# Weights prepared in two parts in the head, a second engine for XL of group 0, and 24 groups kept on the chip

### What does this kernel compute?

```python
# layer 0
v = gn(x)                                  # group norm, 32 groups of 2 channels
y = conv3x3(v, conv_w) + conv_b            # 64 -> 192 channels
f, i, h_tilde = split(y)                   # 64 channels each
diff = f - i
# minimal gated recurrence over the 64 steps of each sequence, from h0:
h = sigmoid(diff) * h + sigmoid(-diff) * g(h_tilde)     # g(z) = z + 0.5 if z >= 0 else sigmoid(z)
x = x + h
# layer 1: masked batch norm, training mode, over all 256 images
u = gn(x)
m = (u.sum(channels) != 0)                 # pixels that count
inv = 1 / sqrt(var of u over the pixels of m, per channel + 1e-3)   # padding counted at pixel (0, 0)
out = x + where(m, u * inv, u)
```

### What does the change do?

It touches the head and the tail.

- Head, transfers: the three weight transfers go first, two from SyncE and one from ScalarE. Of group 0, tile 0 and the separate copy of tile 1 (XA) come next, one image half from each of the two queues; tile 1 inside X comes after them under a semaphore of its own, for which the addition of h in group 0 waits. The identity table is issued by ScalarE with its own semaphore.
- Head, VectorE: subtraction, absolute maximum and exponent of the weights come ahead of the statistics of group 0; scaling and splitting stay behind them.
- Head, TensorE: six matmuls of 512 columns, whose results nobody reads, between the transposes and the wait for the laid weights.
- Head, XL of group 0: tile 1 is subtracted by VectorE, behind the copies of the weights; tile 0 stays on GpSimd.
- Head, ScalarE: in step 0 the gates of group 0, first half, come ahead of the rounding of group 1 to XH.
- Tail: EARLY goes from 11 to 12, so 24 groups are kept and 40 are fetched in the ring. The twelfth buffer is a new tile, `spare`, in which the mask rows MK and the table `counting` now lie; its fetch waits for the last mask spread and for the end of TensorE's run of idle matmuls, which goes from 17 to 13.

```diff
-FIRST, EARLY = 6, 11
+FIRST, EARLY = 6, 12
...
-        counting = sb("counting", [128, D_END], f16)
+        spare = sb("spare", [128, TILES, PX])
+        spare16 = spare[:, :, :].rearrange("p k x -> p (k x)").bitcast(f16)
+        counting = spare16[:, 2 * HALF:2 * HALF + D_END]
...
-        MK = sb("MK", [128, 2, HALF], f16)
+        MK = spare16[:, 0:2 * HALF].rearrange("p (n x) -> p n x", n=2)
...
@@ SyncE
-            load(At(None, 0))
-
             taps = CH * TAPS
-            sp.dma_start(once, table[:, 0:C_STAY]).then_inc(s["weights_in"], 16)
             sp.dma_start(X[0:CH, WT, 0:taps], w_v[0:CH, :]).then_inc(s["weights_in"], 16)
             sp.dma_start(X[0:CH, WT + 1, 0:taps], w_v[CH:2 * CH, :]).then_inc(s["weights_in"], 16)
-            sp.dma_start(X[CH:128, WT, 0:taps], w_v[2 * CH:3 * CH, :]).then_inc(s["weights_in"], 16)
+            sp.dma_start(X[rows_of(0), 0, :], x_v[0, 0]).then_inc(loaded[0], 16)
+            sp.dma_start(XA[rows_of(0), 0, :], x_v[2, 0]).then_inc(loaded[0], 16)
+            for half in range(2):
+                sp.dma_start(X[rows_of(half), 1, :], x_v[3 - half, 0]).then_inc(s["second_tile_in"], 16)
...
-            for n in range(9, 11):
-                sp.wait_ge(s["sq_done"], NT - TILES * (10 - n))
+            sp.wait_ge(s["last_spread"], 2 * TILES)
+            sp.wait_ge(s["pe_idle"], 1)
+            fetch_early(9)
+            for n in range(10, 12):
+                sp.wait_ge(s["sq_done"], NT - TILES * (11 - n))
                 fetch_early(n)
...
@@ TensorE
             last.then_inc(s["transposed"], 1)
+            for n in range(6):
+                mm(conv[:, 2, 0:HALF], ident16[:, :], split[:, 0:HALF], start=True, stop=True)
             pe.wait_ge(s["weights_laid"], 1)
...
-            run_on(17, conv[:, 1, 0:HALF])
+            run_on(13, conv[:, 1, 0:HALF]).then_inc(s["pe_idle"], 1)
...
@@ ScalarE
             def step(g):
                 hidden(g + -1, 1)
-                high(g + 1, 0)
-                high(g + 1, 1)
+                begins = g.i is None and g.plus == 0
+                if not begins:
+                    high(g + 1, 0)
+                    high(g + 1, 1)
                 squares(g + -3, 0)
                 squares(g + -3, 1)
                 forget(g, 0)
                 hidden(g, 0)
+                if begins:
+                    high(g + 1, 0)
+                    high(g + 1, 1)
                 forget(g, 1)
...
+            act.dma_start(X[CH:128, WT, 0:taps], w_v[2 * CH:3 * CH, :]).then_inc(s["weights_in"], 16)
+            act.dma_start(X[rows_of(1), 0, :], x_v[1, 0]).then_inc(loaded[0], 16)
+            act.dma_start(XA[rows_of(1), 0, :], x_v[3, 0]).then_inc(loaded[0], 16)
+            act.dma_start(once, table[:, 0:C_STAY]).then_inc(s["ident_in"], 16)
             act.wait_ge(s["zeroed"], 1)
...
@@ GpSimd: low() leaves out tile 1 of group 0; add_h() of group 0 waits for second_tile_in
...
@@ VectorE
             dve.wait_ge(s["zeroed"], 1)
-            step(At(None, -2))
-
             taps = CH * TAPS
-            dve.wait_ge(s["weights_in"], 64)
-            v.tensor_copy(ident16[:, :], once[:, C_IDENT:C_IDENT + 128])
+            dve.wait_ge(s["weights_in"], 48)
             w = X[:, WT, 0:taps]
             then(v.tensor_tensor(X[0:CH, WT, 0:taps], X[0:CH, WT, 0:taps], X[0:CH, WT + 1, 0:taps], ALU.subtract))
             then(v.tensor_reduce(small[:, 2:3], w, AX, ALU.max, apply_absolute_value=True))
...
+            step(At(None, -2))
+            dve.wait_ge(s["ident_in"], 16)
+            v.tensor_copy(ident16[:, :], once[:, C_IDENT:C_IDENT + 128])
             v.tensor_scalar(own[:, 0:1], small[:, 3:4], 1.0 / (WSCALE * XSCALE), None, ALU.mult)
...
             last.then_inc(s["weights_laid"], 1)
+            dve.wait_ge(s["xh_ready"], TILES)
+            v.tensor_tensor(XL[:, 1, :], XN[:, 1, :], XH[:, 1, :], ALU.subtract).then_inc(s["xl_ready"], 1)
             step(At(None, -1))
```

More of the change, by code:

```diff
@@ L200, in preact_kernel @@
             counts_ready counts_out fold folded pow_in pow_out coef_ready
-            spread_in weights_laid own_ready both_in state_laid bc2_done gain_ready t_done first_fixed tail last_spread out0_ready out1_ready""".split()
+            spread_in weights_laid own_ready both_in state_laid bc2_done gain_ready t_done first_fixed tail last_spread pe_idle second_tile_in ident_in out0_ready out1_ready""".split()
         s = {n: sem(n) for n in names}
@@ L242, in early_group @@
             return (whole(XN[:, :, :]), whole(XA[:, :, :]), flat(XH), flat(XL), flat(MB), whole(Tc[:, :, :]),
-                    whole(H[:, :, :]), whole(F[:, :, :]), whole(S[:, :, :]),
+                    whole(H[:, :, :]), whole(F[:, :, :]), whole(S[:, :, :]), whole(spare[:, :, :]),
                     whole(Y[:, 0:TILES, :]), whole(Y[:, TILES:2 * TILES, :]))[n]
@@ L558, in run_on @@
                 for _ in range(n):
-                    mm(bank, ident16[:, :], counting[:, 0:HALF], start=True, stop=True)
+                    last = mm(bank, ident16[:, :], counting[:, 0:HALF], start=True, stop=True)
+                return last
             run_on(12, stat)
@@ L605, in normal @@
                 wait(act, s["r_ready"], (g + -2).value(1, 3))
-                wait(act, s["xl_ready"], g.value(TILES, k - TILES + 1))
+                begins = g.i is None and g.plus == 1
+                wait(act, s["xl_ready"], TILES if begins else g.value(TILES, k - TILES + 1))
                 nc.scalar.activation(XN[:, k, :], raw_tile(g, k), ACT.Identity, scale=norm[:, 1, k:k + 1],
@@ L675, in step @@
                 normal(g + 2, 1)
+            taps = CH * TAPS
+            act.dma_start(X[CH:128, WT, 0:taps], w_v[2 * CH:3 * CH, :]).then_inc(s["weights_in"], 16)
+            act.dma_start(X[rows_of(1), 0, :], x_v[1, 0]).then_inc(loaded[0], 16)
+            act.dma_start(XA[rows_of(1), 0, :], x_v[3, 0]).then_inc(loaded[0], 16)
+            act.dma_start(once, table[:, 0:C_STAY]).then_inc(s["ident_in"], 16)
             act.wait_ge(s["zeroed"], 1)
@@ L733, in low @@
             def low(g, k):
-                if not g.exists():
+                if not g.exists() or (k == 1 and g.i is None and g.plus == 0):
                     return
@@ L745, in add_h @@
                 wait(pool, s["h_ready"], g.value(2, h + 1))
+                if g.i is None and g.plus == 0:
+                    pool.wait_ge(s["second_tile_in"], 32)
                 at = x_pixels(g, h)
```

### What does the profiler show before the change?

The page is one execution under the profiler, slowest core; times in us unless marked ns, Lnnn a source line. Parts: engine busy times, 40 slices in busy tenths (PEclk is TensorE's granted clock), DMA queues, the critical chain, the costliest instruction groups (busy, mean ns, idle before and its releaser), DMA issues.

```text
span 1862.2 us, 65784 instructions
## 1 busy us (share of the span) xinstructions
PE 1686.2 (91%) x28528; PEld 850.1 (46%) x28528; DVE 1635.9 (88%) x2762; ACT 1201.0 (64%) x1221; POOL 813.0 (44%) x533
## 2 busy tenths in 40 slices
PE   5999999999999999999999999999999999666530
PEld 2555555555555555555555555555555554000000
DVE  5799999999999999999999999999999988999860
ACT  3566666666666666666666666666666664999860
POOL 3555555555555555555555555555555552000000
PEclk9999999999999999999999999999999999555555
DMA  8355555445544444455555544445444416999999
GB/s 177 93 139 138 138 138 134 118 133 133 138 131 133 131 132 129 137 138 138 138 138 137 136 124 130 130 136 146 93 93 93 93 26 228 344 423 423 423 422 380
DMA packets 99317, 316.72 MB, mean 170 GB/s; under 512 B 11072, under 2 KB 44224, under 8 KB 85760
## 3 DMA queue, kind: packets, MB, share of 16 engines
q1 hardware_dynamic: 99072, 312.88, 55.4%
HBM read 190.68 MB, written 122.16 MB: 168 GB/s over the span
## 4 chain that ended last, share of the span: by engine, by line
PE 82%; ACT 8%; DMA 4%; issue 1%; DVE 1%; POOL 0%; SPq 0%; POOLq 0%; DVEq 0%
PE conv L497 79%; ACT conv L707 5%; PE conv L509 3%; DMA X<-x_dram 2%; DMA out_dram<-X 2%; ACT X L715 1%; DMA XA<-in_x 0%; DVE X L1051 0%; POOL X L747 0%; ACT Y L715 0%; DVE wst L975 0%; PE conv L539 0%; ACT Tc L715 0%; ACT XL L715 0%; ACT F L715 0%
## 5 line engine op out<-in xcount | busy, mean ns | idle before, releaser
L497 PE MATMUL conv<-XH,wst 64*64 64x496 f16 (+3 forms) x18432 | 1034.6, 373 | 2.6 <-DVE wst L975 2.6
L497 PEld LDWEIGHTS conv<-XH,wst 64*64 64x64 f16 x18432 | 541.7, 107 | 474.0 <-issue 53.6
L747 POOL TENSOR_TENSOR X<-X,H 128x1024 f32<-128x1024 f32 x127 | 357.6, 2816 | 657.1 <-DVE H L897 657.1
L497 PE MATMUL conv<-XL,wst 64*64 64x496 f16 (+3 forms) x9216 | 534.2, 373 | 0.6 <-issue 0.4
L497 PEld LDWEIGHTS conv<-XL,wst 64*64 64x64 f16 x9216 | 274.0, 107 | 216.9 <-issue 3.3
L641 ACT ACTIVATE S<-conv,both 128x1024 f32<-128x1024 f32 x127 | 153.0, 1204 | 291.5 <-PE conv L497 290.7
L624 ACT ACTIVATE F<-conv,both 128x1024 f32<-128x1024 f32 x128 | 154.2, 1205 | 261.9 <-PE conv L497 261.9
L918 DVE SCALAR_TENSOR_TENSOR Y<-MB,Y 128x1024 f32<-128x1024 f16 x124 | 278.8, 2285 | 0.0
L738 POOL TENSOR_TENSOR XL<-XN,XH 128x1024 f16<-128x1024 f32 x128 | 270.7, 2137 | 6.9 <-ACT XH L616 6.9
L587 PE MATMUL conv<-MA,wst 32*128 32x512 f16 x256 | 129.6, 608 | 93.3 <-DVE X L1051 56.8
L892 DVE TENSOR_TENSOR Tc<-Tc,S 128x1024 f32<-128x1024 f32 x127 | 155.6, 1225 | 56.5 <-ACT Tc L642 56.0
(11 more groups left out here) (143 smaller groups left out, 1112.3 us busy)
## 6 DMA issues: line engine op xcount, KB each, us to landing
X<-in_x SPq DMA_DIRECT2D x128, 512.0 KB, 6.4
x_dram<-X SPq DMA_DIRECT2D x52, 1024.0 KB, 5.9
out_dram<-X SPq DMA_DIRECT2D x72, 512.0 KB, 16.2
XA<-in_x SPq DMA_DIRECT2D x128, 256.0 KB, 7.3
MB<-mask_dram SPq DMA_DIRECT2D x124, 256.0 KB, 4.0
X<-x_dram SPq DMA_DIRECT2D x24, 1024.0 KB, 17.3
Y<-x_dram SPq DMA_DIRECT2D x4, 1024.0 KB, 12.1
out_dram<-Y SPq DMA_DIRECT2D x8, 512.0 KB, 17.2
```

Source lines behind the costliest of these rows:

```text
L497: last = mm(to, wst[rows_of(from_half), TAPS * wpart + tap, outs], source, start=(n == 0), stop=(n == len(PASSES) - 1))
L747: nc.gpsimd.tensor_tensor(at, at, pixels(H, h), ALU.add).then_inc(s["x1_ready"], 1)
```

### What were the times without the change?

| | |
|---|---|
| median of 3 executions | 1864.09 us (1862.7 to 1864.31) |
| profiled execution, its time | 1864.01 us |
| profiled execution, its span | 1862.2 us |
| mean granted TensorE clock | 0.925 |
| PE busy | 1686.2 us (91%) |
| DVE busy | 1635.9 us (88%) |
| ACT busy | 1201.0 us (64%) |
| POOL busy | 813.0 us (44%) |
| DMA, whole span | 316.72 MB, mean 170 GB/s |

### Faster or slower?

Run time stayed within half a per cent, down by 0.25%.

The whole change took 1858.78 us (median of 10 runs, 1857.82 to 1863.34) where the kernel before took 1863.34 us beside it: 4.6 us less, a ratio of 0.9975 with a 95% interval of 0.9967 to 0.9984. The profiled execution has a span of 1857.0 us against 1862.2 us. The forecast was 1857.0 us, 7.1 us less than the time before as first given.

The account below looks back on a forecast made before the run. TensorE was taken to bound the kernel from 23.86 to about 1560 us, transfers at 420 GB/s from about 1600 us. Head -4.5 us and tail -2.6 us sum to -7.1 us: 1857.0 us, 8 in 10 between 1853.5 and 1861.0.

Parts of the forecast that it names:

- 4.5 us and 2.6 us: Whole kernel: the forecast's gains for the head, 4.5 us, and for the tail, 2.6 us.
- The weights' first steps come off the path, and the images land sooner: Head: weights' subtraction, maximum and exponent run while images are on their way, 1.86 us; last image tile lands 0.6 us sooner.
- The six wide matmuls bring the clock: Head, between transposes and convolution: wide multiplications keep TensorE active, winning back 2.3 us of a 2.84 us lower-clock excess.
- TensorE waits for nothing, so whatever starts it earlier moves the end one for one: From the first convolution at 23.86 us to about 1560 us: an earlier TensorE start shortens the whole time equally.
- 0.3 us charged for closeness: Head: 0.3 us deducted from the gain because other engines' work comes close to making the earlier-started TensorE wait.
- the 4.8 us forecast: Head: TensorE's expected lead from sooner images (0.6 us), weights' steps off the path (1.86 us) and the clock (2.3 us).
- VectorE's share of XL and ScalarE's new order keep the earlier start from ending in a wait: Head: half of XL on VectorE and ScalarE's sigmoid ahead of group 1's rounding avoid waits, with 0.3 us charged.
- One fetch less in the full stretch: Tail: one 1.05 MB fetch leaves the 420 GB/s stretch for a 359 GB/s one; 2.3 us of 2.5 us gained.
- 0.3 us from fewer idle matmuls: Tail: four idle matmuls less may start the drain 0.3 us sooner.

### Why was the prediction right in its direction, and 2.5 us too large?

The outcome, 4.6 us less (1858.8 us where 1857.0 us were forecast), has two causes that add up. The changed head alone took 3.5 us off: TensorE begins the convolution about 3 us earlier, at the full clock from its first matmul, and keeps part of that lead through a first pass in which it is busy throughout. The changed tail alone took 1.2 us off (ratio 0.9991, interval to 1.0): one fetch of 1.05 MB less in the stretch in which the transfers are full at 422 GB/s. The forecast had 4.5 us and 2.6 us.

1. **The weights' first steps come off the path, and the images land sooner (forecast 2.5 us).** Right. The subtraction, maximum and exponent end at 8.2 us, the images land in time for statistics at 9.89 us, and the convolution starts at 20.84 us where it was 23.86 us: 3.0 us. The six kernels profiled with this head started it between 20.45 and 21.93 us, 21.2 us on average, the two with the old head at 23.48 and 23.86 us: 2.4 us between the averages.

2. **The six wide matmuls bring the clock (forecast 2.3 us).** Right, and shown by an experiment: without them the first 72 of the convolution took 6.1 us again, not 4.0 us. That kernel had a ratio of 0.9983 to the one before where the whole change has 0.9975, 1.5 us, which the runs don't separate, as the intervals overlap. The profile of before, from which the term was taken, had an expensive case: 6.4 us for those 72, an excess of 2.4 us (the forecast has 2.84 us, since it added the durations of two groups that overlap). With the same old head in front of the new tail they took 5.3 us. The Trainium skill, page "TensorE: Matmul & The Clock Gate", Part 1, says that the number of matmuls at the lower clock differs between runs of one kernel; these two traces agree, with 2.4 and 1.3 us of excess over the 4.0 us.

3. **"TensorE waits for nothing, so whatever starts it earlier moves the end one for one", with 0.3 us charged for closeness.** This is the step that failed. Of 5.4 us of lead at the convolution's 73rd matmul, 4.5 us were left at the 182nd, 4.0 us behind the first channel sums and 3.1 us at the end of the first pass: 2.3 us lost, not 0.3 us. By luck the lead itself was larger than the 4.8 us forecast, which hid 0.6 us of the miss. That it waited for nothing before was true of a schedule that stood 5 us later; what the others do in the first 70 us didn't move with it.

   - *1.0 us at 30.6 us: TensorE's own instructions came late.* The profile names no releaser ("issue"). But queue 8 of the transfers, marked "instruction", brings 223 packets of 16 KB in the whole program, one to every 128 of TensorE's 28,530 matmuls with their weight loads. The stops without a releaser agree with that: all that idled TensorE for over 0.15 us in the first pass lie, in all eight profiles, whole multiples of 127.7 matmuls apart. The queue, kernel after:

```profile
q8 instruction: 223, 3.65, 0.9%
```

   The first of them started at 28.9 us and landed at 30.2 us, when the image loads of groups 1 and 2 had nearly run dry; TensorE stopped ahead of its 224th matmul from 30.6 to 31.5 us. Before, the packet landed at 33.4 us and TensorE came to that matmul at 36.2 us. With the load of group 2 held back by 9 us the packet started at 24.5 us, and the stop was gone, with 5.0 us of lead at the convolution's 200th matmul. That shows this cause. It didn't make the kernel faster (ratio 0.9976), since the late load cost as much further on.

   - *0.4 to 0.5 us at 68 us: the first channel sums wait for Y, the image behind the second norm.* Y of group 0 needs the statistics of that norm, which needs the second half of its recurrence. That half moved forward by only 2.2 us, since ScalarE does it behind the normalisation of group 2, and this waited for GpSimd. The timeline of ScalarE, kernel after:

```profile
35.88 2.00 ACT L625 ACTIVATE XH<-XN 128x1024 f16<-128x1024 f32 x2
39.41 1.21 ACT L633 ACTIVATE F<-conv,both 128x1024 f32<-128x1024 f32 x1 [1.52 <-PE conv L502]
45.06 1.24 ACT L616 ACTIVATE XN<-X,norm 128x1024 f32<-128x1024 f32 x1 [4.44 <-POOL norm L783]
46.20 1.23 ACT L616 ACTIVATE XN<-XA,norm 128x1024 f32<-128x1024 f32 x1
47.33 1.19 ACT L650 ACTIVATE S<-conv,both 128x1024 f32<-128x1024 f32 x1
```

   Before, the same sigmoid, and the first channel sums on TensorE, which waited for nothing:

```profile
49.57 1.20 ACT L641 ACTIVATE S<-conv,both 128x1024 f32<-128x1024 f32 x1 [2.25 <-PE conv L497]
...
72.30 1.06 PE L509 MATMUL conv<-Y,staying 128*32 128x512 f32 x8
```

The sigmoid moved by 2.2 us, against 4.4 us of TensorE's lead there. With ScalarE's old order in step 0 the rounding to XH and so GpSimd's subtraction came earlier, the normalisation began at 41.41 us, and this wait was gone, but TensorE waited 0.9 us for the first sigmoid instead.

   - *0.9 us between the first channel sums and the end of the first pass: stops of the same kind.* They are 0.15 to 1.5 us long, and those beyond 40 us sum to 1.7 us in the trace before, 2.5 us after, and 1.7 to 4.3 us in the other kernels. They recur at the same places of TensorE's stream in kernels with and without the six extra matmuls: ahead of the 26,277th matmul in seven of the eight profiles, ahead of the 24,489th in four. Each time an instruction packet had landed 1.3 to 1.7 us before TensorE went on. Why a packet is late there isn't shown. The two profiles with the old tail have 1.7 us of these stops each, the six with the new one 2.3 to 4.3 us, so a share of the tail's change in them (tiles moved to other places of SBUF, for one) is not excluded; no run tests it. Stops of this size make a time scatter by more than the smaller terms of the change.

4. **VectorE's share of XL and ScalarE's new order keep the earlier start from ending in a wait.** The wait is shown for the first: with both tiles of XL on GpSimd TensorE waited 1.0 us for it. The ratio to the kernel before was 0.9984, not 0.9975, but the intervals overlap, and in that profile the images landed 0.9 us later as well. For the second a swap is shown and no gain: 0.9 us of wait for the sigmoid against 0.4 us for Y, and a ratio of 0.9978 against 0.9975, which the runs can't tell apart.

5. **One fetch less in the full stretch (forecast 2.3 us), and 0.3 us from fewer idle matmuls.** The mechanism is right. The rate from 1575 to 1615 us went from 306 to 332 GB/s, 1.04 MB more in 40 us (with the changed head and the old tail it was 307 GB/s), and behind it the same 422 GB/s moved one fetch less; 1.05 MB at that rate is 2.5 us. In the profiles before and after, the second pass took 2.0 us less from its first matmul to the end (279.0 us against 281.0 us). But it scatters: with the old tail it took 281.0 and, behind the changed head, 279.7 us, with the new one 278.2 to 280.0 us in six kernels, 1.6 us less on average. The runs of the tail alone gave 1.2 us, with an interval that reaches from 3.4 us to nothing. In its profile the second pass was 2.3 us shorter and began 1.3 us later, behind 4.3 us of small stops in the first pass where there were 1.7 us before. The forecast charged nothing for the first pass here; whether the new tail or chance made those stops stays open, and with it why 2.6 us came out as 1.2 us. The 0.3 us didn't show: from the last matmul of the convolution to the second pass's first it was 20.6 us with 17 idle matmuls, and 20.6 to 20.8 us with 13.

### What carries over to other kernels?

A busy engine at the front of a pipeline takes a head start one for one only as far as everything that it will meet moves too: list what it waits for, or nearly waits for, in its first steps, its own instructions included, and charge each by how much that partner moves. An idle time that the profile puts down to "issue" can be read against the instruction packets in the transfer queues, and a burst of loads is a poor neighbour for a long unrolled stream. Where the sum of the forecast comes from one profile, look whether its terms (a clock that rises late, a landing time) are those of a typical execution.

### What did the runs show of the hardware?

TensorE's instructions come as 16 KB transfers through the same transfer engines as the data. In the head the first one started when the data queue had nearly run dry (at 32.0, 28.9 and 24.5 us in three kernels), and TensorE went on 1.3 to 1.7 us behind the landing of a late one. That they are TensorE's follows from their number and from the stops, as said above; the profile names no engine for them. The Trainium skill, page "Runtime: NRT & Kernel Launch", section "Instruction fetch mechanics", says that instructions are fetched ahead in 16 KiB blocks of 256 and that crossing into the next one is mostly hidden. The size agrees (223 packets for 28,530 matmuls and as many weight loads is one to 256 instructions); "mostly" does too, at 1.7 to 4.3 us of stops behind the head in 1860 us.

A clock brought up by the wide matmuls was granted before the convolution in all five profiles that had them; without them the full clock came 3.0 to 5.3 us behind the first matmul of the convolution, in three profiles.
